# Weighted sum of an attention kernel turned round: fp32 exponentials stream through V in 32-column strips

## What was changed

The operands of the weighted sum change places: V of one head (128 keys by 16 columns and a column of ones, in fp32) is the stationary operand, 17 columns wide, and the fp32 exponentials of that head (128 keys by 128 queries) are the moving one. Head h writes to the 32 partitions from 32 * (h % 4) on, in the 128 columns of group h // 4 of one PSUM bank. Neither the exponentials nor V are split any more: VectorE copies V from PSUM in place of ScalarE's copy, VectorE's subtraction and GpSimd's two passes. Behind the loop the sums stand in row 16 of each strip; a matmul with a constant spreads them over the strip, and the output projection takes four matmuls with its weights laid out in strips with zeros between them.

```diff
-        v_st = [ssb(f"v_st{i}", [P, KEYT, H, VS], BF16) for i in range(RING)]
+        v_st = [ssb(f"v_st{i}", [P, KEYT, H, VC]) for i in range(RING)]
...
-            pe.wait_ge(s("weights_lo"), Q4 * c.n(0) + (i + 1))
+            pe.wait_ge(s("weights"), Q4 * c.n(0) + (i + 1))
             if i == 0:
                 pe.wait_ge(s("v_ready"), c.n(1))
-            hi = hi_view(weights_f[i][:, :])
             for h in range(HH):
-                for w in (hi, weights_lo[i][:, :]):
-                    mm = nc.tensor.matmul(o_ps[half][:, h * VS:h * VS + VC], w[:, h * T:(h + 1) * T],
-                                          v_st[b][:, t, half * HH + h, 0:VC], start=False, stop=False,
-                                          skip_group_check=True)
+                head = half * HH + h
+                row, g = PR * (head % NT), head // NT
+                mm = nc.tensor.matmul(o_ps[0][row:row + VC, g * T:(g + 1) * T], v_st[b][:, t, head, :],
+                                      weights_f[i][:, h * T:(h + 1) * T], start=False, stop=False,
+                                      skip_group_check=True)
             mm.then_inc(s("weighted"), 1)
...
         def dve_values(dve, s, c, k):
             b = c.ring(k)
-            dve.wait_ge(s("v_hi"), c.n(k + 1))
-            if c.has(k - 1):
-                dve.wait_ge(s("v_ready"), c.n(k))
-            nc.vector.tensor_tensor(v_rest[:, :].rearrange("p (t h d) -> p t h d", t=KEYT, h=H),
-                                    v_ps3.rearrange("p t (h d) -> p t h d", h=H), v_st[b][:, :, :, 0:HD],
-                                    ALU.subtract).then_inc(s("v_rest"), 1)
-
-        def dve_weights(dve, s, c, i):
-
-            dve.wait_ge(s("weights"), Q4 * c.n(0) + (i + 1))
-            nc.vector.tensor_tensor(weights_lo[i][:, :], weights_f[i][:, :], hi_view(weights_f[i][:, :]),
-                                    ALU.subtract).then_inc(s("weights_lo"), 1)
+            dve.wait_ge(s("values"), c.n(k + 1))
+            if c.has(k - RING):
+                dve.wait_ge(s("weighted"), Q4 * c.n(k - RING + 1))
+            nc.vector.tensor_copy(v_st[b][:, :, :, 0:HD], v_ps3.rearrange("p t (h d) -> p t h d", h=H))\
+              .then_inc(s("v_ready"), 1)
...
             def body(c):
-                for i in range(Q4):
-                    dve_weights(dve, s, c, i)
-                    if i == 1 and c.has(AHEAD):
-                        dve_keys(dve, s, c, AHEAD)
-                    if i == 3 and c.has(2):
-                        dve_values(dve, s, c, 2)
+                if c.has(AHEAD):
+                    dve_keys(dve, s, c, AHEAD)
+                if c.has(2):
+                    dve_values(dve, s, c, 2)
             chunks(dve, body)
...
+            nc.vector.tensor_scalar(den_ok[:, :, :], o_ps[0][:, :].rearrange("p (g q) -> p g q", g=H // NT), FIN, None,
+                                    ALU.is_lt).then_inc(epi("den_ok"), 1)
...
+            for g in range(H // NT):
+                pe.wait_ge(epi("attended"), g + 1)
+                nc.tensor.matmul(s_ps[g // 2][:, g % 2 * 512:g % 2 * 512 + T], at["spread"], o_sb[:, g, :],
+                                 start=True, stop=True).then_inc(epi("den_ps"), 1)
+            for g in range(H // NT):
+                pe.wait_ge(epi("xa_t"), g + 1)
+                mm = nc.tensor.matmul(k_ps[:, 0:D], xa_t[:, g, :], wo_sb[:, g, :], start=(g == 0),
+                                      stop=(g == H // NT - 1))
```

More of the change, by code:

```diff
@@ L48 @@
 HH = H // 2
-VP = 3
-VC = VP * HD + 1
-VS = VC + 1
+VC = HD + 1
+NT = P // PR
 NSLOT = 3
@@ L67 @@
 MAXK = 64
-CONST = {"ident": P, "pair": 2, "eye": H, "causal": P, "head": H // KT, "slot": E * EW}
+CONST = {"ident": P, "pair": 2, "eye": H, "causal": P, "head": H // KT, "slot": E * EW, "spread": P, "den": 1}
 EARLY = P + 2 + H
@@ L86, in constants @@
         "slot": np.broadcast_to(np.arange(E * EW), (P, E * EW)),
+        "spread": (r[:, None] == r[None, :] // PR * PR + HD),
+        "den": (r[:, None] % PR == HD),
     }
@@ L114, in perceiver_kernel @@
         m1_sb = sb("m1_sb", [P, E, KT, F])
-        wo_sb = sb("wo_sb", [P, KT, D])
+        wo_sb = sb("wo_sb", [P, H // NT, D])
         w1_sb = sb("w1_sb", [P, KT, 3 * D])
@@ L132, in perceiver_kernel @@
         zero = sb("zero", [P, 1])
-        den_ok = sb("den_ok", [P, H])
+        o_sb = sb("o_sb", [P, H // NT, T])
+        den_ok = sb("den_ok", [P, H // NT, T])
         n_ok = sb("n_ok", [P, 1])
@@ L152, in perceiver_kernel @@
         weights_f = [ssb(f"weights_f{i}", [P, HH * T]) for i in range(4)]
-        weights_lo = [ssb(f"weights_lo{i}", [P, HH * T], FP16) for i in range(4)]
         kst = [ssb(f"kst{i}", [P, NPAIR, GC * CH], F32R) for i in range(2)]
@@ L159, in perceiver_kernel @@
         k_lo = [ssb(f"k_lo{i}", [P, KT, GC * CH], F32R) for i in range(2)]
-        v_st = [ssb(f"v_st{i}", [P, KEYT, H, VS], BF16) for i in range(RING)]
-        v_rest = ssb("v_rest", [P, KEYT * D])
+        v_st = [ssb(f"v_st{i}", [P, KEYT, H, VC]) for i in range(RING)]
         q_st = ssb("q_st", [P, NPAIR, 2, T], F32R)
@@ L172, in perceiver_kernel @@
         m2_sb = sb("m2_sb", [P, E, FT, D])
-        xa = sb("xa", [P, H, HD])
-        rden = sb("rden", [P, H])
-        xa_t = sb("xa_t", [P, KT, T])
+        rden = sb("rden", [P, H // NT, T])
+        xa_t = sb("xa_t", [P, H // NT, T])
         x1 = sb("x1", [P, D])
@@ L218, in perceiver_kernel @@
         v_ps3 = v_ps[:, :].rearrange("p (t d) -> p t d", t=KEYT)
-        def hi_view(a):
-            return a.bitcast(BF16).rearrange("p (n t) -> p n t", t=2)[:, :, 1]
         pro = Sems(nc, ctx, "pro")
@@ L228, in perceiver_kernel @@
         gmax = Sems(nc, ctx, "gmax")
-        ROW_DMAS = 9
+        ROW_DMAS = 8 + 2 * NT
         CLEARED = 5 + RING
@@ L357, in weight_loads @@
                 sp.dma_start(c_sb[:, EARLY:], consts[:, EARLY:]).then_inc(pro("rows"), 16)
-                for dst, src in ((wo_sb, wo), (w1_sb, w1), (w2_sb, w2), (wg_sb, wg)):
+                for dst, src in ((w1_sb, w1), (w2_sb, w2), (wg_sb, wg)):
                     sp.dma_start(dst[:, :, :], src).then_inc(pro("rows"), 16)
+            if c == 2:
+                sp.wait_ge(pro("wo_zero"), 1)
+                for j in range(NT):
+                    for odd in range(2):
+                        row = P // 2 * odd + HD * j
+                        sp.dma_start(wo_sb[PR * j:PR * j + HD, odd::2, :], wo[row:row + HD, :, :])\
+                          .then_inc(pro("rows"), 16)
             if c == 1:
@@ L398, in pool_ctx_lo @@
                                     ALU.subtract).then_inc(s("ctx_lo"), 1)
[L400 to L410, removed]
         def pool_rstd(pool, s):
@@ L437, in pool_pass @@
             pool_ctx_lo(pool, s, c, 3)
-            pool_values(pool, s, c, 0)
+            if first:
+                pool.wait_ge(s("ctx_lo"), 4)
+                pool_ones(pool, 0, slice(CH, GC * CH), CLEARED + 4)
             pool_ctx_lo(pool, s, c, 4)
-            pool_values(pool, s, c, 1)
             if first:
-                pool.wait_ge(s("v_ready"), 2)
-                pool_ones(pool, 0, slice(CH, GC * CH), CLEARED + 4)
+                nc.gpsimd.memset(wo_sb[:, :, :], 0.0).then_inc(pro("wo_zero"), 1)
             def body(c):
@@ L447, in body @@
                     pool_ctx_lo(pool, s, c, AHEAD + 1)
-                if c.has(2):
-                    pool_values(pool, s, c, 2)
             chunks(pool, body)
@@ L473, in pe_values @@
                 if c.has(k - 1):
-                    pe.wait_ge(s("v_rest"), c.n(k))
+                    pe.wait_ge(s("v_ready"), c.n(k))
             n = 0
@@ L547, in pe_pass @@
         def pe_pass(pe, s, first):
-            for half in [0, 1] * (WARM if first else 1):
+            for half in [1, 0] * (WARM if first else 1):
                 nc.tensor.matmul(o_ps[half][:, :], zeros[:, 0:P], zeros[:, :], start=True, stop=False,
@@ L643, in dve_stack @@
                       .then_inc(s("stack0"), 16)
[L645 to L651, removed]
         def act_weights(act, s, c, i):
@@ L674, in act_pass @@
                 query_pair(act, 1)
-            act_values(act, s, c, 0)
             act_ctx_hi(act, s, c, 3)
@@ L680, in act_pass @@
             act_keys(act, s, c, 3)
-            act_values(act, s, c, 1)
             load(act, s, c, 6)
@@ L690, in body @@
                         act_keys(act, s, c, AHEAD)
-                    if i == 3 and c.has(2):
-                        act_values(act, s, c, 2)
                     if i == 3 and c.has(AHEAD + 3):
@@ L835, in _ @@
             if_overflowed(sp, general)
-            sp.wait_ge(epi("attended"), 1)
+            sp.wait_ge(epi("attended"), H // NT)
             for e in range(E):
@@ L910, in _ @@
             dve_pass(dve, fast, True)
-            den = [o_ps[half][:, 0:HH * VS].rearrange("p (h c) -> p h c", c=VS)[:, :, VC - 1] for half in range(2)]
             dve.wait_ge(fast("weighted"), Q4 * NCH)
[L915 to L919, removed]
```

(31 more changed lines are left out.)

## The program it belongs to

```python
q = proj(xq, Wq); k = proj(xk, Wk); v = proj(xv, Wv)      # xk = xv = ctx, 12544 x 256
dot = scaling * jnp.einsum('bmhf,bnhf->bhmn', q, k)
attn = jax.nn.softmax(dot, axis=-1)
out = jnp.einsum('bhmn,bnhf->bmhf', attn, v)              # 128 x 16 x 16
Wo_hf = Wo.reshape(EMBED_DIM, NUM_HEADS, HEAD_DIM)
return jnp.einsum('bmhf,ehf->bme', out, Wo_hf) + bo
```

## Baseline

| what | before |
|---|---|
| time, median of 3 runs (lowest to highest) | 482.49 us (482.37 to 482.68) |
| profiled execution: span from its first to its last instruction | 479.5 us |
| busy over the span: TensorE, VectorE, ScalarE, GpSimd | 406.4, 427.3, 279.9, 290.9 us |
| busy from 200 to 280 us: TensorE, VectorE, ScalarE, GpSimd | 70.97, 79.49, 53.97, 57.15 us |
| mean granted TensorE clock, whole span; 200 to 280 us | 0.947; 0.97 |
| DMA share from 200 to 280 us | 0.65 |

### Its profile

One profiled execution on the slowest core, in us unless ns is written; L12 is line 12 of the kernel. 1 busy time (PEld: TensorE's weight loads), 2 busy tenths in 40 slices (PEclk: granted clock), 3 DMA queues, 4 the chain that ended last, 5 costly groups with the idle time before them and its releaser, 6 DMA issues.

```text
span 479.5 us, 13640 instructions
## 1 busy us (share of the span) xinstructions
PE 406.4 (85%) x5465; PEld 368.0 (77%) x5467; DVE 427.3 (89%) x371; ACT 279.9 (58%) x359; POOL 290.9 (61%) x170
## 2 busy tenths in 40 slices
PE   7497989888998898899888988998898889747797
PEld 4497979888888797789777987897888878634344
DVE  4947999999999999999999999999999999973622
ACT  3326767766767576568575766675676767530010
POOL 5538567686768676867677676768676866600000
PEclk9858989999989999899999899998998999987999
DMA  5165876449638756577487476674973555009800
GB/s 192 44 155 131 236 170 147 116 102 253 154 83 207 175 135 180 122 168 211 87 234 153 103 203 153 140 206 92 220 189 79 127 133 129 8 5 357 344 2 12
DMA packets 25378, 71.42 MB, mean 149 GB/s; under 512 B 6144, under 2 KB 7040, under 8 KB 23296
## 3 DMA queue, kind: packets, MB, share of 16 engines
q1 hardware_dynamic: 18576, 58.63, 47.7%
q10 hardware_dynamic: 6768, 12.32, 9.4%
HBM read 33.05 MB, written 0.13 MB: 69 GB/s over the span
## 4 chain that ended last, share of the span: by engine, by line
DVE 33%; issue 25%; POOL 21%; PE 13%; ACT 5%; ACTq 2%; DVEq 1%; DMA 1%; POOLq 0%; SPq 0%
DVE weights_lo L715 22%; POOL ctx_lo L397 10%; POOL v_st L405 9%; ACT weights_f L657 5%; DVE v_rest L708 3%; PE k_ps L462 3%; POOL v_st L409 2%; DVE k_lo L700 2%; DVE kst L642 2%; ACTq L334 2%; PE s_ps L1153 2%; PE s_ps L497 1%; PE k_ps L1172 1%; PE s_ps L1106 1%; PE o_ps L511 1%
## 5 line engine op out<-in xcount | busy, mean ns | idle before, releaser
L715 DVE TENSOR_TENSOR weights_lo<-weights_f 128x1024 f16<-128x1024 f32 x196 | 333.3, 1736 | 6.7 <-ACT weights_f L657 4.3
L657 ACT ACTIVATE weights_f<-s_ps 128x1024 f32<-128x1024 f32 x196 | 200.1, 1025 | 124.5 <-POOL ctx_lo L397 67.5
L405 POOL TENSOR_TENSOR v_st<-v_rest,zero 128x512 bf16<-128x512 f32 x49 | 78.5, 1602 | 115.3 <-DVE v_rest L708 115.3
L497 PE MATMUL s_ps<-q_st,kst 128*128 128x256 f32 x784 | 135.6, 297 | 0.2
L497 PEld LDWEIGHTS s_ps<-q_st,kst 128*128 128x128 f32 x784 | 109.1, 195 | 0.9 <-issue 0.4
L397 POOL TENSOR_TENSOR ctx_lo<-ctx_f,ctx_hi 128x512 fp32r<-128x512 f32 x49 | 104.0, 2122 | 9.3 <-ACT ctx_hi L600 9.2
L511 PE MATMUL o_ps<-v_st,weights_f 128*128 128x49 bf16 x1568 | 100.5, 186 | 8.2 <-DVE weights_lo L715 6.8
L409 POOL TENSOR_TENSOR v_st<-v_rest,v_st 128x512 bf16<-128x512 f32 x49 | 97.3, 1987 | 3.8
L511 PEld LDWEIGHTS o_ps<-v_st,weights_f 128*128 128x128 bf16 x1568 | 86.8, 98 | 16.5 <-DVE weights_lo L715 10.8
L511 PE MATMUL o_ps<-v_st,weights_lo 128*128 128x49 bf16 x1568 | 98.4, 184 | 0.0
L462 PE MATMUL k_ps<-ctx_hi,wk_hi 128*128 128x256 f32 x196 | 47.3, 326 | 48.8 <-POOL ctx_lo L397 41.6
(11 more groups left out here) (133 smaller groups left out, 331.8 us busy)
## 6 DMA issues: line engine op xcount, KB each, us to landing
kst<-k_hi SPq DMA_DIRECT2D x192, 128.0 KB, 3.9
m_sb<-in_m SPq DMA_DIRECT2D x16, 1024.0 KB, 5.6
kst<-k_lo SPq DMA_DIRECT2D x96, 128.0 KB, 3.7
ctx_f<-in_ctx_t ACTq DMA_DIRECT2D x47, 256.0 KB, 3.4
wq_sb<-in_wq SPq DMA_DIRECT2D x1, 768.0 KB, 5.7
w_sb<-in_w SPq DMA_DIRECT2D x1, 768.0 KB, 5.3
ctx_f<-in_ctx_t SPq DMA_DIRECT2D x2, 256.0 KB, 4.3
m_sb<-in_wk SPq DMA_DIRECT2D x1, 256.0 KB, 3.0
```

The costliest lines, as they stand in the source:

```text
L405: nc.gpsimd.tensor_tensor(v_st[b][:, :, :, HD:2 * HD], rest, zero[:, :].unsqueeze(2).unsqueeze(3).to_broadcast([P, KEYT, H, HD]), ALU.add) ...
L497: mm = nc.tensor.matmul(s_ps[half][:, j * 2 * T:(j + 1) * 2 * T], kst[b][:, p, key0:key0 + P], q_st[:, p, :, :].rearrange("p a q -> p (a q ...
L657: nc.scalar.activation(weights_f[i][:, :], s_ps[i % 2][:, :], ACT.Exp).then_inc(s("weights"), 1)
L715: nc.vector.tensor_tensor(weights_lo[i][:, :], weights_f[i][:, :], hi_view(weights_f[i][:, :]), ALU.subtract).then_inc(s("weights_lo"), 1)
```

## A guess before measuring

TensorE was to bound the loop: 4.8 us full matmuls plus 1.8 us strips, with waits about 6.9 us a chunk. 49 chunks save some 55 us, the end costs 1 to 2 us, giving 428 us, range 408 to 458.

## Timing with the edit

Change in run time: -9.4%.

The changed kernel takes 437.45 us (433.17 to 437.86, four runs) where the kernel before takes 482.43 us (482.13 to 482.68): a ratio of 0.9056, 95% interval 0.9011 to 0.9102, so faster by about 45 us. The profiled execution took 437.71 us, its span is 435.9 us.

The account below looks back on a forecast made before the run.

Parts of the forecast that it names:

- the new owner: Steady loop: with the remainders and V's split passes gone, TensorE sets the pace instead of VectorE, about 6.9 us a chunk.
- what held the loop before: Loop before the change: VectorE sets the pace, busy 79.5 of 80 us, 69.9 us of that on fp16 remainders of exponentials.
- GpSimd's subtraction of the context: Loop after the change: GpSimd keeps little more than this one subtraction, priced at 2.2 us a chunk.
- TensorE's chunk: Loop after the change: 4.8 us for projections and scores plus 1.8 us weighted sum, with waits about 6.9 us a chunk.
- waits in the queues: TensorE's loop: waits in the in-order queues lift a chunk from 6.6 us to about 6.9 us.
- what the turning costs: Weighted sum on TensorE: 64 short bf16 matmuls at 1.6 us a chunk become 32 fp32 strip matmuls at 1.8 us.
- the end: Behind the loop: 1 to 2 us longer, from the test reading 512 columns and four output projection matmuls.
- The rival: Weighted sum: strips do not overlap, 0.23 us a matmul, about 680 us; two overlapping, near 495 us; chance of slower 0.12.
- The sum: Whole kernel: 49 chunks save 1.1 to 1.15 us each, some 55 us, less 1 to 2 us at the end.

## Review

### Why the prediction was right, and where it was wrong

- **The main cause.** The kernel became faster, 437.45 us for 482.43, because VectorE's work on the exponentials and GpSimd's work on V no longer stood in each other's way, and the loop passed to TensorE, which is busy 80.00 us of 80 where it was busy 70.97. The prediction had the new owner right, and the time, 437.45 us for 428, lies in its range of 408 to 458.
- **Wrong step: what held the loop before.** The prediction took VectorE's fp16 remainders of the exponentials, four of 1.78 us a chunk, for the limit by their own work. With only the split of V taken out of the kernel before, every remainder kept, the kernel took 411.6 us for 481.4, and the remainder's median fell from 1.71 to 1.22 us. With only the remainders taken out it took 408.4 us, and GpSimd's two passes over V fell from 1.95 and 2.02 us to 1.04 and 1.16. With both out it took 406.0 us: the second half adds next to nothing. The limit was the two together: 4 x 1.22 + 1.04 + 1.16 + 1.29 = 8.4 us of work that hardly overlapped, in a chunk of 8.0 us. VectorE's busy share of 79.49 in 80 us was in part waiting for GpSimd inside its instructions. The same slip priced GpSimd's subtraction of the context at 2.2 us in the changed kernel, where it took 1.28. The change takes both halves away, so the forecast did not suffer from this; that was luck.
- **What bears that out on the chip.** The remainder reads two operands from SBUF, and it slowed down: 1.21 to 1.23 us in the 28 cases without a GpSimd instruction beside it, a median of 1.90 us in the other 168. VectorE's subtraction for the keys, which reads one operand from PSUM, took 0.68 us though GpSimd worked beside it in 46 of 49 cases. The Trainium skill, page "SBUF — State Buffer", section "SBUF: two separate sides", says that a VectorE instruction with two SBUF inputs and a GpSimd instruction that reads SBUF take an exclusive lock for a whole instruction each. By that rule the two kinds of instruction add up and the PSUM reader is spared; the trace agrees, with 8.4 us of solo work in the 8.0 us chunk, where neighbours overlap by about 0.14 us (a remainder ended 1.08 us after GpSimd's instruction, for 1.22 alone).
- **Mis-sized: TensorE's chunk.** Predicted 4.8 us of full matmuls, 1.8 us of strips and 0.3 us of waits, 6.9 us in all. Measured 7.16 us. Both paces were right: the full matmuls kept their 0.24 us a pair, 4.8 us a chunk, and the strips, four instructions every 109 ns, make 54.5 ns a matmul for 56, 1.7 us. The other 0.6 us a chunk lies at the four switches between full width and strips, a term that the prediction did not have. Its 0.3 us were for waits in the queues, and none show: TensorE was busy 80.00 us of 80.
- **Mis-sized: what the turning costs.** The prediction set 1.6 us of short bf16 matmuls against 1.8 us of strips and left it at that. The kernel with the vector work gone but the old weighted sum takes 406.0 us, the changed one 437.5. By their profiled spans, 402.7 and 435.9 us, the turned sum gives back 24 us in the loop (0.54 us a chunk, of which some 0.46 us are the switches) and 5 us behind it; another 4 us lie ahead of the loop, and their cause is open. That kernel has zeros for the low parts; the turned sum is one way to have the accuracy without them.
- **Mis-sized: the end.** Predicted 1 to 2 us longer, measured 5.2 us. The test on the sums cost 1.0 us more, as thought; the division had not been counted: four reciprocals of 128x128 at 0.95 us each stand in the chain where two of 128x8 at 0.20 us stood, and with the four-part projection that stretch grew by 3.6 us.
- **The rival did not come.** It was that the fp32 strips would not overlap and the kernel would take 680 us, or 495 us with two at once (by the prediction's own prices, 4.8 us and twice 1.8 us a chunk, nearer 503). With four heads in a row on the same strip it took 567.6 us, 73 ns an instruction for 31; in the order of the change, neighbours on different strips, the overlap holds. The rival's price for a strip that works alone, 0.23 us a matmul, was about right: the starts read as those of one strip are 109 ns apart, 0.22 us a matmul (no run used one strip alone). What kept the run with shared strips below 680 us is that neighbouring strips still overlapped in part.
- **The sum.** The loop shrank by 49.5 us, where some 55 us were predicted, and the end took 5.2 us back; ahead of the loop 0.7 us were lost. The first 45 chunks gave 42.8 us (364.4 to 321.6), 0.95 us each where 1.1 were predicted. The last four, which have no keys left to project, gave 6.7 us (27.4 to 20.7), 1.7 us each. The prediction did not tell them apart, and by luck they made up for part of the dearer chunk.

### What to carry to other kernels

When two engines both look busy and the same instruction takes 1.2 us at one time and 1.7 or 2.2 us at another, read the shortest and the median duration before calling the busier engine the limit: removing either side of the conflict may free the loop, and the cheaper one to remove may not be the one with the larger bar. Here taking out GpSimd's two passes over V, 2.2 of the 8.4 us (with VectorE's subtraction of 0.68 us ahead of them), was enough. And when the limit passes to another engine, price the change on that engine first: 0.54 us a chunk on TensorE cost about a third of what the freed engines had to give (the loop was 391.8 us before, 318.2 us with the vector work gone, and 342.3 us with the change). Count the switches between kinds of matmul as a term of their own: here they cost about 0.15 us each, four to a chunk. Fewer and longer runs of strips would have fewer of them; no run here tried that.

### What the runs showed of the hardware

- VectorE and GpSimd stretch each other's instructions: 1.71 against 1.22 us for 1,024 columns with two SBUF operands, and 2.24 against 1.29 us for GpSimd's subtraction of 512 columns. VectorE's subtraction with one operand in PSUM keeps its 0.68 us.
- fp32 matmuls of 17 columns by 128 cost 31 ns an instruction on changing strips and 73 ns when four heads in a row share one, switches counted in. By their starts it is 27 ns on four strips in rotation (a round of four every 109 ns in all 96 half chunks whose 32 starts stand together in the trace), and 109 ns on one strip, if the four rows of eight starts, 109 ns apart, that each half chunk shows with shared strips are its four strips. The Trainium skill, page "TensorE: Matmul & The Clock Gate", section "Why this matters for your kernels", states a speed-up of 2.38 for three column tiles of 512 columns; the factor of 4 seen here is for four strips in a longer run of short fp32 matmuls, and no run here has the shape of that figure.
- A change from full-width matmuls to strips and back costs 0.31 us a half chunk beyond the two paces, where one to short full-width matmuls and back costs 0.08 us.
- VectorE's reciprocal of 128x128 in fp32 takes 0.95 us, where the multiplication of the same size takes 0.29 us.
- What the switch between full width and strips is spent on stays open: 0.09 us pass ahead of the first strip, 0.1 us behind the last, and another 0.1 us before the second full-width matmul.
